# Experts in units of 256 tokens, with the weights of the first layer stationary

### What does this kernel compute?

```python
x = x + attention(layernorm(x), ...)              # x: (4, 2048, 256)
xf = layernorm(x).reshape(-1, 256)                # 8192 tokens
logits = xf @ Wr + br                             # 8 experts
topk_w, topk_idx = top_k(logits, 2)
topk_w = softmax(topk_w)
gate = sum(one_hot(topk_idx, 8) * topk_w[..., None], axis=1)
h = relu(einsum('th,ehf->etf', xf, W1) + b1)      # hidden 512
y = einsum('etf,efh->eth', h, W2) + b2
x = x + einsum('te,eth->th', gate, y)
```

### Which lines change?

The expert stage takes units of 256 list entries (two tiles of one expert) in place of tiles of 128, 39 units in each pass in place of 71 tiles. In the first layer the weights are now the stationary operand and the transposed rows the moving one, 256 columns wide, so that the sums come out with the hidden index on the partitions and need no transpose; the bias is then one number per partition. ScalarE copies the weights of the unit's expert to a fixed place first (two buffers for the high part, one for the low one). The second layer's output goes with its bias straight into the unused half of the row buffer. GpSimd alternates scatters and gathers of half units, and a row buffer's halves come free one by one; the late second halves of the second pass are gathered two units at once and the others in between. The first bias is loaded once, untiled, and transposed on TensorE, no longer broadcast to all partitions; the buffer of mix that shared its place has one of its own.

```diff
-PASS_TILES = (B * T + E * (P - 1)) // P
-TILE_COUNT = TOP * PASS_TILES
+PAIR = 2
+UNIT = PAIR * P
+PASS_UNITS = (B * T + E * (UNIT - 1)) // UNIT
+UNIT_COUNT = TOP * PASS_UNITS
 REGION = B * T
-LIST_ROWS = TOP * E * REGION + E * P
+LIST_ROWS = TOP * E * REGION + E * UNIT
...
+LISTS = 8
+ROWBUFS = 6
 EARLY_ROWS = ROWBUFS - 1
-MORE = PASS_TILES - E
-
-
-def rows_landed(s):
-
-    early = range(PASS_TILES, PASS_TILES + EARLY_ROWS)
-    return 16 * (s // ROWBUFS + 1 + len([t for t in early if t < s and t % ROWBUFS == s % ROWBUFS]))
-
-
-def experts(nc, block, slots_made, listed_rows, w_sb, numbers, counts, entry, slots, biases, biases_in, rows_dram, pairs_dram, list_dram, out):
+LAGGING = 2
+MORE = PASS_UNITS - E
+
+
+def rows_landed(u):
+
+    early = range(PASS_UNITS, PASS_UNITS + EARLY_ROWS)
+    return 16 * PAIR * (u // ROWBUFS + 1 + len([t for t in early if t < u and t % ROWBUFS == u % ROWBUFS]))
...
+        x_hi = sb("x_hi", [P, 2, CC, UNIT], F32R)
+        x_lo = sb("x_lo", [P, 2, CC, UNIT], F32R)
+        h_hi = sb("h_hi", [P, 2, FO, UNIT], F32R)
+        h_lo = sb("h_lo", [P, 2, FO, UNIT], F32R)
+        h = sb("h", [P, FO, UNIT])
+        xn = sb("xn5", [P, 2, PAIR, C])
+        first_hi = sb("first_hi", [P, 2, CC, F], F32R)
+        first_lo = sb("first_lo", [P, CC, F], F32R)
...
+            def index(u, t):
+                return bass.IndirectOffsetOnAxis(ap=lists[:, u % LISTS, t, 0:1], axis=0)
+
+            def room(u, t):
+                pool.wait_ge(list_in[u % LISTS], 16 * (u // LISTS + 1))
+                if u >= ROWBUFS:
+                    pool.wait_ge(scattered[u % ROWBUFS][t], 16 * (u // ROWBUFS))
...
+            def gather_ahead(u, t):
+                if u < PASS_UNITS or PASS_UNITS + EARLY_ROWS <= u < UNIT_COUNT:
+                    gather(u, t)
+                elif u < UNIT_COUNT:
+                    gather_first_half(u, t)
+
+            def scatter(u, t):
+                to, lo = (pairs_dram, 0) if u < PASS_UNITS else (out_v, C)
+                pool.wait_ge(z_made, PAIR * u + t + 1)
+                pool.indirect_dma_start(to[:, :], index(u, t), rows[:, u % ROWBUFS, t, lo:2 * C], None,
+                                        bounds_check=B * T - 1, oob_is_err=False
+                                        ).then_inc(scattered[u % ROWBUFS][t], 16)
 
             pool.wait_ge(slots_made, NB)
             make_identity(nc, pool, ident, ident_made)
-            for s in range(ROWBUFS - 1):
-                gather(s)
-            for s in range(TILE_COUNT):
-                scatter(s)
-                ahead = s + ROWBUFS - 1
-                if ahead < PASS_TILES or PASS_TILES + EARLY_ROWS <= ahead < TILE_COUNT:
-                    gather(ahead)
-                elif ahead < TILE_COUNT:
-                    gather_first_half(ahead)
-                if s == PASS_TILES - 1:
-                    for u in range(ROWBUFS):
-                        pool.wait_ge(scattered[u], 16 * len(range(u, PASS_TILES, ROWBUFS)))
-                    for ahead in range(PASS_TILES, PASS_TILES + EARLY_ROWS):
-                        gather_second_half(ahead)
-            for u in range(ROWBUFS):
-                pool.wait_ge(scattered[u], 16 * len(range(u, TILE_COUNT, ROWBUFS)))
+            for u in range(ROWBUFS - 1):
+                for t in range(PAIR):
+                    gather(u, t)
+            gather(ROWBUFS - 1, 0)
...
+            for u in range(UNIT_COUNT):
+                scatter(u, 0)
+                gather_ahead(u + ROWBUFS - 1, 1)
+                if PASS_UNITS <= u and u + 2 < PASS_UNITS + EARLY_ROWS:
+                    gather_second_half(u + 2, 0)
+                scatter(u, 1)
+                if u == PASS_UNITS - 1:
+                    for i in range(ROWBUFS):
+                        for t in range(PAIR):
+                            pool.wait_ge(scattered[i][t], 16 * len(range(i, PASS_UNITS, ROWBUFS)))
+                    for early in range(PASS_UNITS, PASS_UNITS + 2):
+                        for t in range(PAIR):
+                            gather_second_half(early, t)
+                gather_ahead(u + ROWBUFS, 0)
+                if PASS_UNITS <= u and u + 2 < PASS_UNITS + EARLY_ROWS:
+                    gather_second_half(u + 2, 1)
...
+            def copy_high(u, e):
+                if u >= 2:
+                    act.wait_ge(h_summed, 2 * (u - 1))
+                nc.scalar.copy(first_hi[:, u % 2, :, :], w_hi[:, bass.ds(e * CC, CC), :]).then_inc(first_copied, 1)
+
+            def copy_low(u, e):
+                if u:
+                    act.wait_ge(h_summed, 2 * u)
+                nc.scalar.copy(first_lo[:, :, :], w_lo[:, bass.ds(e * CC, CC), :]).then_inc(first_copied, 1)
+
+            def normalise(u):
+                act.wait_ge(list_in[u % LISTS], 16 * (u // LISTS + 1))
+                act.wait_ge(gathered[u % ROWBUFS], rows_landed(u))
+                if u >= 2:
+                    act.wait_ge(x_turned, u - 1)
+                for t in range(PAIR):
+                    last = nc.scalar.activation(xn[:, u % 2, t, :], rows[:, u % ROWBUFS, t, 0:C], ACT.Identity,
+                                                scale=lists[:, u % LISTS, t, 2:3].bitcast(F32),
+                                                bias=lists[:, u % LISTS, t, 3:4].bitcast(F32))
+                last.then_inc(xn_made, 1)
+
+            def high_rows(u):
+                act.wait_ge(x_turned, u + 1)
+                nc.scalar.copy(x_hi[:, u % 2, :, :].rearrange("p a n -> p (a n)"), ps_x[u % 2][:, :]
+                               ).then_inc(x_hi_made, 1)
+
+            def high_hidden(u, half):
+                act.wait_ge(h_made, 2 * u + half + 1)
+                if u >= 2:
+                    act.wait_ge(y_summed, u - 1)
+                pair = slice(2 * half, 2 * half + 2)
+                nc.scalar.activation(h_hi[:, u % 2, pair, :].rearrange("p f n -> p (f n)"),
+                                     h[:, pair, :].rearrange("p f n -> p (f n)"), ACT.Relu).then_inc(h_hi_made, 1)
...
+                if u + 2 < UNIT_COUNT:
+                    high_rows(u + 2)
+                if u + 2 < UNIT_COUNT:
+                    copy_high(u + 2, es[u % 2 + 2])
+                if u + 3 < UNIT_COUNT:
+                    normalise(u + 3)
+                if u + 2 < UNIT_COUNT:
+                    copy_low(u + 2, es[u % 2 + 2])
+                if u + 1 < UNIT_COUNT:
+                    high_hidden(u + 1, 0)
+                    high_hidden(u + 1, 1)
...
+            def add_bias(u, e, half):
+                dve.wait_ge(h_summed, 2 * u + half + 1)
+                if u:
+                    dve.wait_ge(h_lo_made, 2 * u + half - 1)
+                nc.vector.tensor_tensor(out=h[:, 2 * half:2 * half + 2, :],
+                                        in0=ps_h[u % 2][half][:, :].rearrange("p (f n) -> p f n", f=2),
+                                        in1=b1_sb[:, bass.ds(e * FO + 2 * half, 2)].unsqueeze(2).broadcast_to(
+                                            [P, 2, UNIT]), op=ALU.add).then_inc(h_made, 1)
...
+            def spare_half(u):
+                return slice(C, 2 * C) if u < PASS_UNITS else slice(0, C)
+
+            def add_second_bias(u, e):
+                dve.wait_ge(y_summed, u + 1)
+                nc.vector.tensor_tensor(out=rows[:, u % ROWBUFS, :, spare_half(u)],
+                                        in0=ps_y[u % 2][:, :].rearrange("p (t c) -> p t c", t=PAIR),
+                                        in1=b2_sb[:, bass.ds(e, 1), :].broadcast_to([P, PAIR, C]),
                                         op=ALU.add).then_inc(y_made, 1)
...
+            def finish_rows(u):
+                k = u - PASS_UNITS
+                if k == 1 or k == LAGGING:
+                    add_rows(u - 1)
+                if not 0 <= k < LAGGING:
+                    add_rows(u)
...
             es = experts_at(dve, expert_of, 0)
             low_rows(0)
             dve.wait_ge(biases_in, 32)
+            dve.wait_ge(bias_made, 1)
             low_rows(1)
+            add_bias(0, es[0], 0)
+            add_bias(0, es[0], 1)
+            low_hidden(0, 0)
+            low_hidden(0, 1)
+            for u in range(UNIT_COUNT):
+                if u % 2 == 0:
+                    es = experts_at(dve, expert_of, u)
+                if u:
+                    add_second_bias(u - 1, before)
+                before = es[u % 2]
+                if u + 2 < UNIT_COUNT:
+                    low_rows(u + 2)
+                if u:
+                    finish_rows(u - 1)
+                if u + 1 < UNIT_COUNT:
+                    add_bias(u + 1, es[u % 2 + 1], 0)
+                    add_bias(u + 1, es[u % 2 + 1], 1)
+                    low_hidden(u + 1, 0)
+                    low_hidden(u + 1, 1)
+            add_second_bias(UNIT_COUNT - 1, before)
+            finish_rows(UNIT_COUNT - 1)
...
+            def first_layer(u):
+                pe.wait_ge(first_copied, 2 * u + 2)
```

(68 more changed lines are left out.)

320 lines of the change are left out of this document (108 added, 212 removed).

### Where does the old version spend its time?

The page is one execution under the profiler, slowest core; times in us unless marked ns, Lnnn a source line. Parts: engine busy times, 40 slices in busy tenths (PEclk is TensorE's granted clock), DMA queues, the critical chain, the costliest instruction groups (busy, mean ns, idle before and its releaser), DMA issues. The chain is left out here.

```text
span 2729.7 us, 48214 instructions
## 1 busy us (share of the span) xinstructions
PE 2397.4 (88%) x15842; PEld 1354.7 (50%) x15842; DVE 2045.6 (75%) x5000; ACT 1581.8 (58%) x2716; POOL 827.1 (30%) x1132
## 2 busy tenths in 40 slices
PE   6885799999999999999999999998777389998998
PEld 6674333333333333333333334332444278887897
DVE  3876898888989998988889889960355457765776
ACT  3663177766777776777777777777433234433443
POOL 1443021211221211211211211212055655555554
PEclk7997599989999999999999999998888689999999
DMA  3777714324234334324324414100576323323332
GB/s 143 260 261 216 114 38 63 58 56 100 49 66 63 55 60 62 62 54 61 68 48 63 73 42 63 31 30 10 210 204 176 99 92 111 110 94 97 109 110 72
DMA packets 147717, 256.02 MB, mean 94 GB/s; under 512 B 72967, under 2 KB 92041, under 8 KB 139156
## 3 DMA queue, kind: packets, MB, share of 16 engines
q1 hardware_dynamic: 114544, 164.96, 27.2%
q0 software_dynamic: 29904, 80.65, 9.0%
q10 hardware_dynamic: 3028, 7.33, 1.6%
HBM read 147.65 MB, written 107.76 MB: 94 GB/s over the span
## 5 line engine op out<-in xcount | busy, mean ns | idle before, releaser
L865 ACT ACTIVATE prob<-ps_s 128x512 f32<-128x512 f32 (+5 forms) x1620 | 1078.5, 714 | 474.1 <-PE ps_s L963 471.5
L888 DVE TENSOR_REDUCE maxes<-ps_m 128x2 f32<-128x1024 f32 x768 | 914.1, 1222 | 119.2 <-PE ps_m L1004 116.2
L963 PE MATMUL ps_s<-q_st,k_st 50*128 50x512 f32 (+3 forms) x2560 | 608.3, 411 | 77.1 <-ACT prob L865 56.7
L1004 PE MATMUL ps_m<-k_st,q_st 48*128 48x512 f32 (+3 forms) x2560 | 606.6, 445 | 74.5 <-DVE maxes L888 39.7
L984 PE MATMUL ps_o<-prob,v_sb 128*17 128x512 f32 (+3 forms) x5120 | 614.3, 553 | 1.4 <-ACT prob L865 0.7
L814 POOL TENSOR_SCALAR_AFFINE_SELECT prob<-prob 128x256 f32<-128x256 f32 x512 | 204.1, 408 | 1350.5 <-ACT prob L865 1219.9
L1004 PEld LDWEIGHTS ps_m<-k_st,q_st 48*128 48x128 f32 x2560 | 274.0, 192 | 536.8 <-DVE maxes L888 261.4
L892 DVE CUSTOM_DVE_ANT_0 junk<-ps_m,causal 128x128 f32<-128x128 f32 (+3 forms) x1024 | 453.1, 484 | 48.5 <-PE ps_m L1004 46.8
L963 PEld LDWEIGHTS ps_s<-q_st,k_st 50*128 50x128 f32 x2560 | 318.4, 190 | 299.7 <-ACT prob L865 225.0
L1741 ACT ACTIVATE h_hi<-ps_turned 128x512 fp32r<-128x512 f32 x142 | 85.2, 600 | 225.2 <-PE ps_turned L1856 145.4
L94 PE MATMUL ps_out<-experts_hi,h_lo 128*128 (+1 forms) x568 | 171.7, 302 | 0.0
(11 more groups left out here) (187 smaller groups left out, 3078.2 us busy)
## 6 DMA issues: line engine op xcount, KB each, us to landing
parts_dram<-parts SPq DMA_DIRECT2D x64, 512.0 KB, 3.8
q_st<-parts_dram SPq DMA_DIRECT2D x84, 256.0 KB, 8.8
k_st<-parts_dram SPq DMA_DIRECT2D x84, 256.0 KB, 18.1
v_dram<-v_out SPq DMA_DIRECT2D x16, 544.0 KB, 5.5
xin<-in_L_attn_x SPq DMA_DIRECT2D x16, 512.0 KB, 6.0
ffn_raw<-in_L_ffn_W POOLq DMA_DIRECT2D x32, 256.0 KB, 5.2
y_dram<-y_sb SPq DMA_DIRECT2D x64, 128.0 KB, 2.1
split_hi<-ffn_hi POOLq DMA_DIRECT2D x16, 512.0 KB, 3.2
```

What stands on the lines that cost most here:

```text
L865: last_exp = nc.scalar.activation(prob[:, at:at + n, lo:TB], bank[:, 0:n, lo:TB], ACT.Exp, scale=DH ** -0.5)
L888: return nc.vector.tensor_reduce(maxes[:, 2 * pair:2 * pair + 2, qt, kc], bank[:, :, :], AX.X, ALU.max)
L963: mm = nc.tensor.matmul(ps_s[k % 2][:, i, lo:TB], k_st[half(h % 2, ROWS), w % BUFS, h // 2, kt * P:(kt + 1) * P], q_st[half(h % 2, ROWS), ...
L1004: mm = nc.tensor.matmul(ps_m[slot][:, i, 0:wide], q_st[half(i, STACK), w % BUFS, pair, qt * P:(qt + 1) * P], k_st[half(i, STACK), w % BUFS ...
```

### What were the times without the change?

| | |
|---|---|
| time before | 2733.15 us (2732.62 to 2736.4, 3 runs) |
| time of the profiled execution | 2731.48 us |
| its span in the profile | 2729.7 us |
| expert stage, its first normalisation on ScalarE | starts at 2188.6 us |
| busy over the span | PE 88%, DVE 75%, ACT 58%, POOL 30% |
| granted TensorE clock, mean | 0.935 |

### What did the forecast say?

TensorE was taken to bound the expert stage. Unit work -13 us, change of pass -4 and start +4 summed to -13 us, rounded to 2721 us for the likeliest case, range 2704 to 2744 us.

### Faster or slower?

The edit cost 1.4% of the run time.

| | time, us | against the kernel before |
|---|---|---|
| before | 2735.73 (median of 16 runs) | |
| changed | 2774.22 (median of 16 runs) | ratio 1.0136 [1.0102, 1.0170] |

The account below looks back on a forecast made before the run.

Parts of the forecast that it names:

- the work of TensorE: Expert stage: a 256-token unit takes 6.3 us against 7.1 for two tiles; with padding, 491 us replaces 504, gaining 13 us.
- the load of ScalarE and VectorE: Steady expert stage: ScalarE, which gets the weight copies, and VectorE each take about 5.1 us of a 6.3 us unit.
- both fit beneath TensorE: Steady expert stage: ScalarE and VectorE, about 5.1 us each, stay under TensorE's 6.3 us per unit, but not by much.
- these 3.3 us: TensorE's idle time in one of two windows (3.3 + 7.1 us), both placed at the change of pass.
- The strongest counter-case: Expert stage: in-order wait stretches units to 6.7 us, 78 units to 523 us, kernel to about 2750 us; chance of slower 0.18.
- The change of pass was to return 4 us: Between the two passes: interleaved second gathers, with room of two units, return about 4 us of TensorE's idle time.
- The start: Start of the expert stage: a fill of double size costs about 4 us.
- The forecast's own terms: Whole kernel: -13 us of unit work, -4 at the change of pass, +4 at the start, sum -13 us.

Follow-up runs that it names:

- run 38: No run label: in the changed kernel, 38 of 40 first-layer signals due 4 us or more after the start of a run of transfers came late.
- run 18: No run label: in the changed kernel, 18 of 88 first-layer signals due earlier in a run of transfers or outside of one came late.

### Why was the prediction wrong?

**What was right: the work of TensorE.** The forecast priced a unit of 256 tokens at 6.3 us against 7.1 us for two tiles of 128. An undisturbed unit takes 6.15 us. With the padding, 78 units of 6.15 us in place of 142 tiles of 3.54 us are 23 us less clean work, where the forecast had 13.

**What was right: the load of ScalarE and VectorE.** A copy of 1024 columns was estimated at 1.05 us and takes 1.04 to 1.05 us. Both engines were priced at about 5.1 us per unit and fit below TensorE: with GpSimd's gathers left out, 36 distances of units in a row were 6.15 us, and in 160 us (26 units) ScalarE was busy for 120.4 and VectorE for 123.7 us.

**The step that failed: "both fit beneath TensorE", so a unit runs at TensorE's own pace.** It asked whether each engine has time for its work, and not what an engine's way of working does to another one. The main cause of the slowdown is that long runs of GpSimd's indirect transfers hold back TensorE's completion signals, and with them everything that waits for its sums. Before, a tile brought one scatter and one gather, 2.3 us of each 3.54 us, and then a pause of 1.2 us on GpSimd. A unit brings four, 5.0 us of 6.15 us, and they come at once: both halves of the unit's rows are made within 0.5 us, and the row buffers free their halves, so that nothing parts the four. Runs of four to eight became the rule (46 of 70). Of the first-layer signals due 4 us or more after the start of a run 38 of 40 came late, of those due in the first 2 us or outside of a run 18 of 88; the latest came 5.9 us late. In places TensorE's own records have holes of 0.9 us too, and after the longer stops the clock is at half for 3.4 us.

Two runs show this as cause and not as consequence. The kernel before, with its unchanged transfers issued in runs of eight, took 2979.98 us in place of 2734.67 us. Its first pass alone took 124.6 us more, and there ScalarE never waited for rows, while each run of eight held TensorE's signals until 1.6 to 1.7 us after its end. (In its second pass the gathers also came too late for the rows, so the whole 245 us is not the price of held signals.) The changed kernel with the gathers of the first pass left out ran the steady part of that pass at 6.15 us per unit without a late signal, and the second pass, with its gathers, at 7.10 us. It took 2760.4 us, a gain of 14 us where 22 to 32 were expected.

Sized by the changed kernel's trace, the disturbances outside the change of pass are 60.1 us, 9.4 before: 51 us more against the 25.5 us by which the distances of undisturbed work became shorter. What the runs don't show is how the transfers reach TensorE's signals. The Trainium skill, page "SBUF — State Buffer", section "SBUF: two separate sides", says that engine ports and DMA ports are disjoint, so that a DMA can't be slowed by a compute operation nor the other way round. The traces don't contradict this for TensorE's work: in the runs of eight 3.4 us of it went on while its signals were held. But what waits for TensorE was slowed, in a pass where only the order of the transfers had changed. By which path, and whether the 0.9 us holes in the changed kernel are of the same kind, stays open. Late instructions are not seen behind these holes: the 16 KB packets that bring instructions took 0.9 to 1.6 us in the changed kernel's first pass, and up to 1.8 us in that of the kernel without gathers, which has no hole.

**The effect stood in the trace of the kernel before.** GpSimd once started a scatter 2 us late and then issued six transfers without a pause, in the middle of steady work:

```profile
2391.97 1.02 POOL L1701 DMA_INDIRECT pairs_dram<-rows,lists  x1 [3.43 <-issue]
...
2398.53 0.98 POOL L1676 DMA_INDIRECT rows<-rows_dram,lists  x1 [0.31 <-issue]
```

```profile
2400.65 0.37 ACT L1737 CAST x_hi<-ps_rows 128x256 fp32r<-128x256 f32 x1 [4.01 <-remote]
```

The transposes that ScalarE waits for are recorded as over at 2396.90, their signal came at 2400.62. TensorE was idle for 3.3 us. The prediction read these 3.3 us as part of the change of pass, which comes some 65 us later.

**The strongest counter-case named the right engine with the wrong mechanism and size.** It had an in-order wait, of ScalarE's copies or of GpSimd's four transfers, that stretches a unit to 6.7 us. The copies were not it: without them the kernel still took 2752.51 us (1.0079 [1.0053, 1.0105]) and a unit 6.92 us; with rings of three halves for them 2764.65 us. The units of the first pass came at 7.08 us, and ScalarE's one wait above 0.3 us there that ended with the landing of a gather took 0.99 us.

**The change of pass was to return 4 us and cost 10 more.** The forecast took TensorE's idle time there for the price of late second gathers. In the kernel before it was held signals again: while GpSimd issued eleven transfers in a row, from 2463.7 to 2477.3 us, the signals of work recorded as over from 2469.03 to 2473.83 us were held until 2477.94 to 2479.64 us, and ScalarE never waited for rows. The changed kernel has an in-order wait there that was not seen before. Its GpSimd and ScalarE:

```profile
2505.29 0.99 POOL L1706 DMA_INDIRECT rows<-pairs_dram,late  x1 [3.27 <-issue]
...
2513.47 0.99 POOL L1691 DMA_INDIRECT rows<-pairs_dram,lists  x1 [0.30 <-issue]
...
2523.37 1.25 POOL L1719 DMA_INDIRECT out<-rows,lists  x1 [3.77 <-DVE rows L1859]
2524.93 0.98 POOL L1691 DMA_INDIRECT rows<-pairs_dram,lists  x1 [0.31 <-issue]
```

```profile
2516.96 1.09 ACT L1767 ACTIVATE xn<-rows,lists 128x256 f32<-128x256 f32 x2 [8.52 <-issue]
...
2528.34 1.09 ACT L1767 ACTIVATE xn<-rows,lists 128x256 f32<-128x256 f32 x2 [6.88 <-issue]
```

The sixth unit of the second pass can be gathered only once the first pass is scattered, and its second half stands in GpSimd's queue behind four second halves, a gather and a scatter. It was issued at 2513.47 and landed at 2516.89, and ScalarE's normalisation started 0.07 us later; TensorE stood still for 6.07 us until 2518.11. The seventh unit's gather stood behind a scatter that waited for VectorE, and landed at 2528.27, 0.07 us ahead of the next normalisation. These two distances exceed the clean pace by 12.0 us. The other 8.8 us of the 20.8 come with late signals, three of them together at 2545.90 to 2546.09 us.

**The start was forecast at +4 us and measured at +3.2 us**, from the last list scatter to the first product of the first layer. The forecast's own terms, -13 us on the 2733.15 us of before, give 2720 us and not the 2721 written, which changes nothing.

**Other explanations that fell.** The orientation of the products and the number of TensorE's instructions (with the first layer's rows stationary again the kernel took 2754.39 us, a unit 6.71 us); the data (with rows of zeros 2793.56 us); an overload by TensorE's own density (with eight transposes more in each unit 2841.01 us, and the stops stayed). Some of these runs gained up to 0.6% of the kernel against the changed one; a stage with more slack may suffer less from a late signal, but this was not measured, nor how these gains divide. Nor was it shown that spacing the transfers saves the change: one added wait, which parted them by pauses mostly under 0.8 us, left the time at 2774.68 us, a unit at 6.94 us and 71 of 141 first-layer signals late. How long a pause has to be, and how much the share of time counts beside the length of a run, stays open.

### What carries over to other kernels?

Price GpSimd's indirect transfers by the length of their back-to-back runs, and not only by their busy share: pairs with a pause of 1.2 us between them left TensorE undisturbed here, and the same transfers in runs of eight made the first pass 124.6 us longer. When tiles are merged, look at what the merge bunches, and at what each gather stands behind in its engine's queue. Where an engine waits with the releaser "remote", or TensorE has holes with the releaser "issue", lay the timelines of all engines side by side: the cause may be one that no semaphore names. A gap in the steady part of the kernel before is worth an explanation of its own before a forecast counts it to the nearest change of stage.

### What did the runs show of the hardware?

- TensorE's completion signals are held back by long runs of GpSimd's indirect transfers (128 rows each, 1.0 us with 0.3 us between). Of those due 4 us or more after the start of a run 38 of 40 came over 0.6 us late in the changed kernel. With runs of eight the signals of the last 3.9 us of TensorE's work came within 0.31 us of each other, at 2306.74 to 2307.05 us, 1.6 us after the run's end.
- ScalarE's and VectorE's signals were not held: in the changed kernel none of 694 came more than 0.01 us after its instruction's end.
- The record of TensorE ran ahead of its signals: a product recorded as ending at 2326.22 released its waiter at 2329.63. The Trainium skill, page "Perfetto Trace Analysis", section "Tensor Engine Instruction (MATMUL, LD_WEIGHTS)", says that the end which the profiler reports for TensorE is computed, not observed. The trace agrees that the start of a waiting instruction tells more than the recorded end; undisturbed, the signal came 0.01 to 0.02 us after it.
- A stop of TensorE from 2278.1 to 2282.1, with a few products in it, was followed by 3.4 us at a granted clock of 0.50, the lower of the two levels (1.2 GHz), with 0.21 us per 256-column product in place of 0.12.
- ScalarE copies 128x1024 values to the fp32r type in 1.04 to 1.05 us.
